# Second cross attention of a gated two-layer block on one core: banks, exponentials and fills laid out anew

## The chip, the cores and the metric

The kernel runs on one core of one Trainium2 chip. The metric is the device time of one execution in microseconds. TensorE (PE) multiplies matrices, with its weight loads (PEld) shown apart; VectorE (DVE) and ScalarE (ACT) read the products out of PSUM; GpSimd (POOL) copies within SBUF; SyncE (SP) issues the DMAs. Each engine works off its own queue in order, and semaphores tie the queues together. PSUM has eight banks of 128 partitions x 512 float32.

## The reference, cut to what matters

The program is a block of two layers: cross attention, a routed attention, a second cross attention, a mixture of experts, each added to `x` through a gate. The change touches the second cross attention alone:

```python
# x: 8 batches of 256 rows x 128; y = ctx_768: 8 batches of 1601 rows x 96
h, dh = 16, 8                                  # 16 heads of 8
q = (einsum('bld,ed->ble', x, Wq) + bq).reshape(b, l, h, dh)
kv = (einsum('bmc,ec->bme', y, Wkv) + bkv).reshape(b, m, h, 2 * dh)
k, v = kv[..., :dh], kv[..., dh:]
att = softmax(einsum('blhd,bmhd->blmh', q, k) / sqrt(dh), axis=2)
out = einsum('blmh,bmhd->blhd', att, v).reshape(b, l, 128)
return einsum('bld,ed->ble', out, Wo) + bo
```

## The kernel before

`narrow_attention` computes this stage. Its eight batches run one after the other: batch 0 written out, batches 1 to 6 as three turns of a loop with two batches in its body, batch 7 written out (`over`). In a batch there are eight **passes** (`NP`), one for each pair of heads; a pass's number is `p`. Four heads form a group, so a group serves an even and an odd pass (`g, h = divmod(p, 2)`). The 1601 keys are 13 **tiles** of 128, the last of 65 (`KT`); two tiles make a step `u`, of which a pass has seven (`STEPS`).

Queries and keys are kept as float16 in three parts (the value, its rounding error, and again), so that a product of 128 rows gives nearly float32 accuracy: `q16`, `k16`. The rows beyond hold the shift that softmax subtracts.

What TensorE does for one pass:

- **scores** (`score`, L1581): keys x queries of the two heads, one 128x512 product per tile, into the `scores` banks. Before, a step's two tiles fill a set of two banks, and there are two sets (`SETS`): four banks. ScalarE takes the exponential of a whole step at once, 1024 columns (L1666), into `prob`.
- **value products** (`attend`, L1597): values x probabilities, into the one bank `pacc`. Each tile and head is a product with 32 output rows, so four of them stand side by side in the array's four column groups. They are issued in three bursts: `ATTEND` says that steps 0 and 1 follow in slot 2, steps 2 and 3 in slot 4, and steps 4, 5 and 6 in slot 0 of the next pass. When a pass is done ScalarE copies `pacc` to `acc` (`keep_acc`, L1655).
- **fills**: small products beside, each into the next bank of the `helper` ring (`RING`, three banks), in an order that `items` writes out and that TensorE, ScalarE and VectorE all walk. A fill `f` waits until VectorE has freed fill `f - 3`. The kinds: `max` (L1519, 16 in a pass: scores of the pass after next, transposed, of which VectorE takes the maximum over 401 columns, L1731), `turn` (L1526, the shift of the next pass turned, which VectorE subtracts in `q16`, L1745), `project` (L1533, `acc` of the pass before turned upright, copied by L1751), `q` (L1494) and `k` (L1503), queries and one of four key chunks of the group after next, which ScalarE first copies as float16 (L1643) and VectorE then splits (L1713), `v` (L1509, three value tiles of the next batch), `turn_out` (L1541) and `output` (L1548), the batch's output, added to `x` by L1775.

In slot `u` TensorE issues the scores of step `u + 1`, then the bursts due, then the fills of the slot. ScalarE takes the exponential of step `u`, then the copies of the slot's fills. VectorE takes the fills in order. `na_` stands ahead of the tiles of this stage in the profile. `RING` is also used by the first cross attention, which the change leaves alone.

Of the kernel before, what the change touches and what calls it, by code (L numbers as in the profile page):

```python
# [23 lines left out]
P = 128  # L24
# [8 lines left out]
TB = S // P  # L33
# [1261 lines left out]
def narrow_attention(nc, A, x, xnT, bias, gate, ident, weights, *later):  # L1295
# [4 lines left out]

    MAXIMA = 2 * TB * NC
# [4 lines left out]
    PROBS = 7  # L1306
    ATTEND = {2: (0, 1), 4: (2, 3), 0: (4, 5, 6)}
    SETS = 2
# [35 lines left out]
    assert len(START) % RING == 0 and count(True, False) % RING == 0 and MIDDLE % RING == 0  # L1344
# [4 lines left out]
    def fill_of(p, it, first):  # L1349
# [8 lines left out]
        raise ValueError(it)  # L1358

# [10 lines left out]
    with ExitStack() as ctx:  # L1370
# [5 lines left out]
        kh = m.sb("kh", [P, RING, KCHUNK[0][1]], F16)  # L1376
# [6 lines left out]
        prob = m.sb("prob", [P, PROBS, 2, 2 * S])  # L1383
# [7 lines left out]
        scores = m.ps("scores", [P, SETS, 2, 2 * S])  # L1391
        helper = m.ps("helper", [P, RING, 512])
# [40 lines left out]
        with nc.Block() as block:  # L1433
# [52 lines left out]
            def _(pe):  # L1486
                def fill(f):
                    if not (isinstance(f, int) and f < RING):
                        pe.wait_ge(freed, f - RING + 1)
# [54 lines left out]
                def output(b, f, bank):  # L1544
                    pe.wait_ge(attnT_ready, b + 1)
                    fill(f)
                    for i in range(TB):
                        ins = pe.matmul(helper[:, bank, i * P:(i + 1) * P], attnT[:, i * P:(i + 1) * P],  # L1548
                                        wo[:, :], start=True, stop=True)
                    ins.then_inc(filled, 1)  # L1550

                def beside(it, b, par, f, bank):
# [16 lines left out]
                    else:  # L1569
                        output(b - 1, f, bank)  # L1570

                def score(b, p, u, shifted):
                    n = b * PER_BATCH + p * STEPS + u
                    if u == 0:
# [5 lines left out]
                    for i, t in enumerate(tiles(u)):  # L1580
                        ins = pe.matmul(scores[0:keys(t), (p + u) % SETS, i, :],  # L1581
                                        k16[:, group(p), t * P:t * P + keys(t)],
                                        q16[:, group(p), h:h + 2, :].rearrange("r j q -> r (j q)"),
                                        start=True, stop=True)
                    ins.then_inc(scores_ready, 1)

                def attend(b, p, u):
                    n = b * PER_BATCH + p * STEPS + u
# [4 lines left out]
                    pe.wait_ge(exp_done, n + 1)  # L1593
                    for i, t in enumerate(tiles(u)):
                        for j in range(2):
                            r = QD * (2 * i + j)
                            ins = pe.matmul(pacc[r:r + QD, 0:S], vst[0:keys(t), p % 2, t, j, :],  # L1597
                                            prob[0:keys(t), (p * STEPS + u) % PROBS, i, j * S:(j + 1) * S],
                                            start=(u == 0), stop=(t >= KT - 2))
                    ins.then_inc(pv_done, 1)  # L1600

                def batch(b, par, first, last):
# [696 lines left out]
```

## Time and profile before

| | us |
|---|---|
| median of 3 runs | 3604.67 |
| lowest, highest | 3600.89, 3610.59 |
| profiled execution | 3609.91 |
| its span | 3608.2 |
| mean granted TensorE clock in it | 0.941 of 2.4 GHz |

| engine | busy us | share of the span |
|---|---|---|
| TensorE products | 3236.5 | 90% |
| TensorE weight loads | 1785.4 | 49% |
| VectorE | 2635.6 | 73% |
| ScalarE | 1918.4 | 53% |
| GpSimd | 384.1 | 11% |

The second cross attention lies between about 2160 and 3200 us of the span. A merged row of the timeline ("x3") gives the start of the first of its instructions and the time to the end of the last; products are pipelined, so a row's end lies behind the start of the next one. What TensorE can do per unit of time is therefore read from start to start. In brackets behind a row stands the idle time of the engine before it, and who ended that.

### The profile page before, as it was taken

What the parts mean: (1) busy time and instruction counts of PE and PEld (TensorE: products, weight loads), DVE (VectorE), ACT (ScalarE), POOL (GpSimd) and SP (SyncE); (2) the same over time, 40 slices, a digit from 0 to 9 for tenths busy, and PEclk for the clock granted to TensorE, in tenths of its full rate; (3) what the DMA queues carried; (4) which work ended last, traced back from release to release, by engine and by line L of the source; (5) the groups of instructions that cost most, each with busy time, mean ns of one, the idle gap of its engine ahead of it and who ended that gap; (6) DMA issues with size and microseconds to landing.
All of it is one profiled execution on the core that took longest, in us unless ns stands there. A gap on an engine that the chain in (4) does not pass through costs nothing. (4 is left out here: it accounts for less than half of the span.)

```text
span 3608.2 us, 62110 instructions
## 1 busy us (share of the span) xinstructions
PE 3236.5 (90%) x18792; PEld 1785.4 (49%) x18792; DVE 2635.6 (73%) x5494; ACT 1918.4 (53%) x3051; POOL 384.1 (11%) x418
## 2 busy tenths in 40 slices
PE   3799999999999999989998976888888888869999
PEld 2255555555555555556766752333333333336666
DVE  4788888888888888567777766777677677754444
ACT  1277777777777778953333322555455455543222
POOL 1201010101010100012122211000000000032000
PEclk7699999999999999989988977999999999979999
DMA  3000000000000000000000002000000000000000
GB/s 104 24 1 15 1 15 1 15 1 13 2 13 4 8 1 1 0 1 1 0 0 0 0 8 97 8 8 2 8 8 8 2 8 1 1 1 1 1 0 12
DMA packets 7250, 35.42 MB, mean 10 GB/s; under 512 B 2140, under 2 KB 2505, under 8 KB 5818
## 3 DMA queue, kind: packets, MB, share of 16 engines
q1 hardware_dynamic: 7034, 32.75, 2.7%
q8 instruction: 111, 1.82, 0.2%
q14 instruction: 105, 0.85, 0.1%
HBM read 31.63 MB, written 1.05 MB: 9 GB/s over the span
## 5 line engine op out<-in xcount | busy, mean ns | idle before, releaser
L586 ACT ACTIVATE wa_prob<-wa_banks,wa_lift 128x512 f32<-128x512 f32 (+1 forms) x832 | 576.6, 693 | 289.7 <-DVE wa_prob_lo L660 193.6
L660 DVE TENSOR_TENSOR wa_prob_lo<-wa_prob,wa_prob_hi 128x512 f16<-128x512 f32 (+1 forms) x832 | 626.0, 754 | 100.3 <-ACT wa_prob_hi L586 99.4
L1731 DVE TENSOR_REDUCE na_mx<-na_helper 128x1 f32<-128x401 f32 x1024 | 521.5, 568 | 109.5 <-PE na_helper L1519 104.2
L586 ACT ACTIVATE wa_prob_hi<-wa_banks,wa_lift 128x512 f16<-128x512 f32 (+1 forms) x832 | 577.2, 694 | 0.0
L621 DVE TENSOR_REDUCE wa_mx<-wa_banks 128x401 f32 (+1 forms) x896 | 489.8, 570 | 75.4 <-PE wa_banks L439 73.7
L1666 ACT ACTIVATE na_prob<-na_scores 128x1024 f32<-128x1024 f32 (+1 forms) x448 | 409.0, 959 | 38.8 <-PE na_scores L1581 38.8
L457 PE MATMUL wa_banks<-wa_q_hi,wa_ctx_hi 97*128 (+3 forms) x832 | 320.4, 385 | 12.8 <-DMA wa_q_hi<-wa_shift 8.7
L1519 PE MATMUL na_helper<-na_k,na_q 128*128 128x401 f16 x1024 | 297.0, 343 | 36.2 <-DVE na_mx L1731 9.6
L467 PE MATMUL wa_pacc<-wa_prob_lo,wa_rows_hi 128*97 128x512 f16 (+1 forms) x832 | 317.4, 382 | 9.0 <-DVE wa_prob_lo L660 9.0
L520 PE MATMUL wa_pacc<-wa_prob_hi,wa_rows_hi 128*97 128x512 f16 (+1 forms) x832 | 320.7, 385 | 0.2
L458 PE MATMUL wa_banks<-wa_q_lo,wa_ctx_hi 96*128 (+3 forms) x832 | 318.9, 383 | 0.0
L459 PE MATMUL wa_banks<-wa_q_hi,wa_ctx_lo 96*128 (+3 forms) x832 | 317.1, 381 | 0.0
L522 PE MATMUL wa_pacc<-wa_prob_hi,wa_rows_lo 128*97 128x512 f16 (+1 forms) x832 | 316.9, 381 | 0.0
L439 PE MATMUL wa_banks<-wa_ctx_hi,wa_q_hi 96*128 96x401 f16 x896 | 268.3, 338 | 15.8 <-DVE wa_mx L621 12.3
L1581 PE MATMUL na_scores<-na_q,na_k 128*128 128x512 f16 (+1 forms) x832 | 254.7, 382 | 15.6 <-ACT na_prob L1666 8.7
L1597 PE MATMUL na_pacc<-na_prob,na_vst 128*32 128x256 f32 (+1 forms) x3328 | 235.1, 388 | 0.0
L1643 ACT ACTIVATE na_kh<-na_helper 128x400 f16<-128x400 f32 (+1 forms) x128 | 64.7, 506 | 301.2 <-PE na_helper L1503 301.1
L2061 ACT ACTIVATE ex_gelu<-ex_g,ew_e_b 128x512 f32<-128x512 f32 x144 | 98.9, 687 | 228.8 <-PE ex_g L1988 228.8
L1519 PEld LDWEIGHTS na_helper<-na_k,na_q 128*128 128x128 f16 x1024 | 90.6, 102 | 227.7 <-DVE na_mx L1731 140.8
L2129 DVE SCALAR_TENSOR_TENSOR ex_hidden<-ex_a,ew_e_b,ex_gelu 128x512 f32<-128x512 f32 x144 | 108.2, 751 | 111.4 <-ACT ex_gelu L2061 111.4
L1503 PE MATMUL na_helper<-na_ctxT,nw_n_wk 97*128 97x400 f32 (+1 forms) x256 | 121.4, 561 | 55.5 <-DMA na_ctxT<-ctxT 20.3
L1055 ACT ACTIVATE ra_prob<-ra_prob 128x520 f32<-128x520 f32 x64 | 40.8, 637 | 228.6 <-DVE ra_prob L1160 228.6
(242 smaller groups left out, 4894.0 us busy)
## 6 DMA issues: line engine op xcount, KB each, us to landing
wa_ctx_rows<-ctx_rows SPq DMA_DIRECT2D x8, 630.5 KB, 4.6
wa_ctxT<-ctxT SPq DMA_DIRECT2D x8, 606.6 KB
na_ctxT<-ctxT SPq DMA_DIRECT2D x8, 606.6 KB
ew_e_w<-e_w SPq DMA_DIRECT2D x1, 4608.0 KB
ew_e_w<-e_w SPq DMA_DIRECT2D x1, 2304.0 KB
all_x<-x SPq DMA_DIRECT2D x1, 1024.0 KB, 8.2
rw_r_wq<-r_wq SPq DMA_DIRECT2D x1, 1024.0 KB
rw_r_wk<-r_wk SPq DMA_DIRECT2D x1, 1024.0 KB
```

Source lines behind the costliest of these rows:

```text
L457: pe.matmul(out, ch[:, buf, kk], qh[:, buf, qq], start=True, stop=False)
L458: pe.matmul(out, ch[0:C, buf, kk], ql[0:C, buf, qq], start=False, stop=False)
L459: pe.matmul(out, cl[0:C, buf, kk], qh[0:C, buf, qq], start=False, stop=True).then_inc(scores_ready, 1)
L467: pe.matmul(pacc[0:C1, par, :], rh[ks, buf, t, :], prob_lo[ks, slot, :], start=False, stop=(t == KT - 1)).then_inc(pv_done, 1)
L520: pe.matmul(pacc[0:C1, par, :], rh[ks, buf, t, :], prob_hi[ks, slot, :], start=(t == 0), stop=False)
L522: pe.matmul(pacc[0:C1, par, :], rl[ks, buf, t, :], prob_hi[ks, slot, :], start=False, stop=False)
L586: ins = act.activation(out, scores[0:keys(t), score_slot(t, par), :], ACT.Exp, scale=UNSPLIT, bias=lift[0:keys(t), :])
L621: dve.tensor_reduce(mx[:, bass.ds(MAXIMA * p + k, 1)], helper[:, bank, 0:w], AX_X, ALU.max).then_inc(freed, 1)
L660: dve.tensor_tensor(prob_lo[ks, prob_slot(t), :], prob[ks, prob_slot(t, WRING), :], prob_hi[ks, prob_slot(t), :], ALU.subtract).then_inc(l ...
L1519: pe.matmul(helper[:, bank, 0:w], q16[:, group(p), 2 * (p % 2) + j, q * P:(q + 1) * P], k16[:, group(p), c0:c0 + w], start=True, stop=True ...
L1666: act.activation(prob[0:rows, (p * STEPS + u) % PROBS, 0:w, :], scores[0:rows, (p + u) % SETS, 0:w, :], ACT.Exp, scale=UNSPLIT).then_inc(e ...
L1731: dve.tensor_reduce(mx[:, p % 2, k:k + 1], helper[:, bank, 0:w], AX_X, ALU.max).then_inc(freed, 1)
```

## The change

The four score banks become three single ones (`SETS` = 3), each with one tile, and the bank that this frees goes to the helper ring (`BANKS` = 4). Exponentials are of 512 columns, one per tile. The score of tile `t + 2` is issued in the slot of tile `t`, behind the slot's first fill (`next_score`). The value products are issued step by step, two tiles at a time, in slots 2, 4, ..., 12 and 0. `prob` has one slot per tile of a pass. The fills are placed by tile (13 slots) in place of by step (7): `MAX_SLOTS` for the maxima, the others beside them; `output` is two fills of one product each in place of one fill of two. ScalarE copies `pacc` behind the exponential of tile 1 in place of step 0.

```diff
-    PROBS = 7
-    ATTEND = {2: (0, 1), 4: (2, 3), 0: (4, 5, 6)}
-    SETS = 2
+    PER_TILES = NP * KT
+    ATTEND = {2: (0,), 4: (1,), 6: (2,), 8: (3,), 10: (4,), 12: (5,), 0: (6,)}
+    SETS = 3
+    BANKS = 4
+    MAX_SLOTS = (0, 1, 2, 2, 3, 4, 5, 6, 6, 7, 8, 9, 10, 10, 11, 12)
...
-        slots = [[] for _ in range(STEPS)]
+        slots = [[] for _ in range(KT)]
+        if not (last and p >= NP - 2):
+            for k, t in enumerate(MAX_SLOTS):
+                slots[t].append(("max", p + 2, k))
         if not (last and p == NP - 1):
-            slots[1].append(("turn", p + 1, 0))
+            slots[2].append(("turn", p + 1, 0))
         if not (first and p == 0):
-            slots[2].append(("project", p - 1, 0))
+            slots[3].append(("project", p - 1, 0))
         if p == 0 and not first:
-            slots[4].append(("turn_out", 0, 0))
-            slots[6].append(("output", 0, 0))
-        if not (last and p >= NP - 2):
-            for k in range(MAXIMA):
-                slots[k * STEPS // MAXIMA].append(("max", p + 2, k))
+            slots[6].append(("turn_out", 0, 0))
+            for i in range(TB):
+                slots[10 + i].append(("output", 0, i))
         if not (last and g >= NG - 2):
-            for u, it in ((1, ("q", g + 2, 0)), (3, ("k", g + 2, 0)), (5, ("k", g + 2, 1))) if h == 0 else (
-                    (1, ("k", g + 2, 2)), (3, ("k", g + 2, 3))):
-                slots[u].append(it)
+            for t, it in ((1, ("q", g + 2, 0)), (5, ("k", g + 2, 0)), (9, ("k", g + 2, 1))) if h == 0 else (
+                    (1, ("k", g + 2, 2)), (5, ("k", g + 2, 3))):
+                slots[t].append(it)
         if p == NP - 1 and not last:
-            for u, j in zip((0, 2, 4, 5, 6), range(NV)):
-                slots[u].append(("v", 0, j))
+            for t, j in zip((2, 6, 7, 9, 11), range(NV)):
+                slots[t].append(("v", 0, j))
...
+    def score_bank(p, t):
+        return (p * KT + t) % SETS
+
+    def scored_ago(p, t):
+
+        return (PER_TILES + t - score_bank(0, t)) % SETS or SETS if p == 0 and t < SETS - 1 else SETS
...
-        prob = m.sb("prob", [P, PROBS, 2, 2 * S])
+        prob = m.sb("prob", [P, KT, 2 * S])
...
-        scores = m.ps("scores", [P, SETS, 2, 2 * S])
-        helper = m.ps("helper", [P, RING, 512])
+        scores = m.ps("scores", [P, SETS, 2 * S])
+        helper = m.ps("helper", [P, BANKS, 512])
...
-                    if not (isinstance(f, int) and f < RING):
-                        pe.wait_ge(freed, f - RING + 1)
+                    if not (isinstance(f, int) and f < BANKS):
+                        pe.wait_ge(freed, f - BANKS + 1)
...
-                        pe.wait_ge(exp_done, n - SETS + 1)
+                        pe.wait_ge(exp_done, n - scored_ago(p, t) + 1)
...
-                    pe.wait_ge(exp_done, n + 1)
+                    pe.wait_ge(exp_done, b * PER_TILES + p * KT + tiles(u)[-1] + 1)
...
+                def next_score(b, p, t, last, shifted):
+
+                    if t + 2 < KT:
+                        score(b, p, t + 2, 0)
+                    elif p + 1 < NP:
+                        score(b, p + 1, t + 2 - KT, shifted)
+                    elif not last:
+                        score(b + 1, 0, t + 2 - KT, shifted)
...
-                            for it in slot:
+                            for i, it in enumerate(slot):
+                                if i == 1:
+                                    next_score(b, p, t, last, base + turn_place)
                                 if it[0] == "turn":
                                     turn_place = k
-                                beside(it, b, par, base + k, k % RING)
+                                beside(it, b, par, base + k, k % BANKS)
                                 k += 1
+                            if len(slot) < 2:
+                                next_score(b, p, t, last, base + turn_place)
...
-                            act.activation(prob[0:rows, (p * STEPS + u) % PROBS, 0:w, :],
-                                           scores[0:rows, (p + u) % SETS, 0:w, :], ACT.Exp,
+                            act.activation(prob[0:keys(t), t, :], scores[0:keys(t), score_bank(p, t), :], ACT.Exp,
                                            scale=UNSPLIT).then_inc(exp_done, 1)
-                            if u == 0 and p > 0:
+                            if t == 1 and p > 0:
                                 keep_acc(b, p - 1)
```

## Rows read from the trace of the kernel before

**Rows 1.** The page: span, and busy us of each engine, share, instructions.

```profile
span 3608.2 us, 62110 instructions
PE 3236.5 (90%) x18792; PEld 1785.4 (49%) x18792; DVE 2635.6 (73%) x5494; ACT 1918.4 (53%) x3051; POOL 384.1 (11%) x418
```

**Rows 2.** Windows at batch 1's passes 0, 1, 2, 7: length, busy us, clock, DMA.

```profile
2341.77:2359.25 17.48, 14.53 (x101) 6.38 (x100) 12.83 (x29) 8.24 (x12) 2.08 (x5) 1.00 0.00 1
2359.25:2373.36 14.11, 12.89 (x94) 5.30 (x92) 10.53 (x22) 7.46 (x10) 0.41 (x1) 1.00 0.00 1
2373.36:2388.59 15.23, 13.57 (x95) 5.54 (x93) 11.04 (x23) 8.24 (x12) 1.98 (x5) 1.00 0.01 2
...
2447.38:2465.44 18.06, 16.26 (x119) 8.50 (x117) 13.29 (x27) 7.61 (x10) 0.40 (x1) 1.00 0.01 1
sum 123.67, PE 110.20 PEld 47.39 DVE 90.83 ACT 62.96 POOL 9.62; mean PE 13.77 PEld 5.92 DVE 11.35 ACT 7.87 POOL 1.20
```

**Rows 3.** Waits from 2464 to 2586 us: who, whom, us, times, longest.

```profile
PEld na_helper L1519 <- DVE na_mx L1731: 16.9, 42, 1.4
...
DVE na_k L1713 <- ACT na_kh L1643: 9.2, 16, 0.6
```

**Rows 4.** Timeline of an odd pass, TensorE: start, us, engine, line, tiles.

```profile
2482.82 0.69 PE L1519 MATMUL na_helper<-na_k,na_q 128*128 128x401 f16 x3
...
2483.35 0.59 PE L1581 MATMUL na_scores<-na_q,na_k 128*128 128x512 f16 x2
...
2483.83 0.44 PE L1526 MATMUL na_helper<-all_ident,na_mu 128*128 128x128 f32 x2
...
2484.32 0.83 PE L1519 MATMUL na_helper<-na_k,na_q 128*128 128x401 f16 x2
...
2485.78 0.94 PE L1503 MATMUL na_helper<-na_ctxT,nw_n_wk 97*128 97x400 f32 x2 [0.63 <-DVE na_q L1745]
...
2486.55 0.60 PE L1581 MATMUL na_scores<-na_q,na_k 128*128 128x512 f16 x2
...
2487.08 0.59 PEld L1597 LDWEIGHTS na_pacc<-na_prob,na_vst 128*32 128x32 f32 x16 [0.42 <-issue]
2487.08 1.07 PE L1597 MATMUL na_pacc<-na_prob,na_vst 128*32 128x256 f32 x16
...
2488.08 0.62 PE L1533 MATMUL na_helper<-nw_n_fold,na_acc 128*128 128x18 f32 x4
...
2488.55 0.50 PE L1519 MATMUL na_helper<-na_k,na_q 128*128 128x401 f16 x2
...
2495.50 1.49 PE L1597 MATMUL na_pacc<-na_prob,na_vst 128*32 128x256 f32 x20
...
2496.92 0.28 PEld L1519 LDWEIGHTS na_helper<-na_k,na_q 128*128 128x128 f16 x3 [0.41 <-issue]
```

**Rows 5.** The same pass: ScalarE, VectorE, and a weight load that waits.

```profile
2484.86 0.86 DVE L1745 SCALAR_TENSOR_TENSOR na_q<-na_helper,na_q 32x256 f16<-32x256 f32 x2
2485.75 1.06 DVE L1731 TENSOR_REDUCE na_mx<-na_helper 128x1 f32<-128x401 f32 x2
...
2486.75 0.50 ACT L1643 ACTIVATE na_kh<-na_helper 128x400 f16<-128x400 f32 x1 [2.52 <-PE na_helper L1503]
...
2487.29 0.63 DVE L1713 SCALAR_TENSOR_TENSOR na_k<-na_kh,nw_n_lows,na_helper 128x400 f16<-128x400 f16 x1 [0.48 <-ACT na_kh L1643]
...
2490.03 0.10 PEld L1519 LDWEIGHTS na_helper<-na_k,na_q 128*128 128x128 f16 x1 [0.39 <-DVE na_mx L1731]
```

**Rows 6.** Exponentials on ScalarE: a step of 1024 and the short 512; two of 1024.

```profile
2479.86 1.49 ACT L1666 ACTIVATE na_prob<-na_scores 65x512 f32<-65x512 f32 x2
...
2487.15 1.94 ACT L1666 ACTIVATE na_prob<-na_scores 128x1024 f32<-128x1024 f32 x2
```

**Rows 7.** Windows at the last batch's passes 5 and 6, columns as above.

```profile
3166.84:3178.30 11.46, 11.05 (x89) 4.47 (x88) 9.27 (x20) 6.90 (x8) 0.41 (x1) 1.00 0.01 1
3178.30:3186.86 8.56, 7.56 (x73) 3.14 (x72) 1.05 (x3) 6.57 (x8) 0.40 (x1) 1.00 0.00 1
```

More of the change, by code:

```diff
@@ L1343, in narrow_attention @@
     AHEAD_FILLS = len(START) + count(True, False) - MIDDLE
-    assert len(START) % RING == 0 and count(True, False) % RING == 0 and MIDDLE % RING == 0
+    assert len(START) % BANKS == 0 and count(True, False) % BANKS == 0 and MIDDLE % BANKS == 0
     def fill_base(b, first):
@@ L1542, in turn_out, with output @@
                     ins.then_inc(filled, 1)
-                def output(b, f, bank):
-                    pe.wait_ge(attnT_ready, b + 1)
+                def output(b, i, f, bank):
+                    if i == 0:
+                        pe.wait_ge(attnT_ready, b + 1)
                     fill(f)
[L1547 to L1550, printed above, removed]
+                    pe.matmul(helper[:, bank, 0:P], attnT[:, i * P:(i + 1) * P], wo[:, :],
+                              start=True, stop=True).then_inc(filled, 1)
                 def beside(it, b, par, f, bank):
@@ L1569, in beside, with score @@
                     else:
[L1570 to L1574, printed above, removed]
+                        output(b - 1, k, f, bank)
+                def score(b, p, t, shifted):
+                    n = b * PER_TILES + p * KT + t
+                    if t == 0:
                         pe.wait_ge(freed, shifted + 1)
                     if not (isinstance(n, int) and n < SETS):
-                        pe.wait_ge(exp_done, n - SETS + 1)
+                        pe.wait_ge(exp_done, n - scored_ago(p, t) + 1)
                     h = 2 * (p % 2)
[L1580 to L1585, printed above, removed]
+                    pe.matmul(scores[0:keys(t), score_bank(p, t), :], k16[:, group(p), t * P:t * P + keys(t)],
+                              q16[:, group(p), h:h + 2, :].rearrange("r j q -> r (j q)"),
+                              start=True, stop=True).then_inc(scores_ready, 1)
                 def attend(b, p, u):
-                    n = b * PER_BATCH + p * STEPS + u
                     if u == 0:
@@ L1626, in batch @@
                             attend(b, NP - 1, v)
-                        project(b, NP - 1, base + k, k % RING)
-                        turn_out(b, base + k + 1, (k + 1) % RING)
-                        output(b, base + k + 2, (k + 2) % RING)
+                        project(b, NP - 1, base + k, k % BANKS)
+                        turn_out(b, base + k + 1, (k + 1) % BANKS)
+                        for i in range(TB):
+                            output(b, i, base + k + 2 + i, (k + 2 + i) % BANKS)
                 pe.wait_ge(w_ready, 4)
@@ L1633, in _ @@
                 for f, it in enumerate(START):
-                    beside(it, 0, 1 if it[0] == "v" else 0, f, f % RING)
-                score(0, 0, 0, START.index(("turn", 0, 0)))
+                    beside(it, 0, 1 if it[0] == "v" else 0, f, f % BANKS)
+                for t in range(2):
+                    score(0, 0, t, START.index(("turn", 0, 0)))
                 over(pe, batch)
@@ L1659, in batch @@
                     for p in range(NP):
[L1660 to L1667 removed]
+                        for t, slot in enumerate(items(p, first, last)):
+                            act.wait_ge(scores_ready, b * PER_TILES + p * KT + t + 1)
+                            if t % 2 == 0 and not (first and p == 0):
+                                act.wait_ge(pv_done, b * PER_BATCH + (p - 1) * STEPS + t // 2 + 1)
+                            act.activation(prob[0:keys(t), t, :], scores[0:keys(t), score_bank(p, t), :], ACT.Exp,
                                            scale=UNSPLIT).then_inc(exp_done, 1)
[L1669 removed]
+                            if t == 1 and p > 0:
                                 keep_acc(b, p - 1)
[L1671 removed]
+                            elif t == 1 and not first:
                                 keep_acc(b - 1, NP - 1)
@@ L1768, in keep_attnT, with add_out @@
                     dve.sem_inc(attnT_ready, 1)
-                def add_out(b, f, bank):
+                def add_out(b, i, f, bank):
+                    xt = x[:, TB * b + i, :]
                     dve.wait_ge(x_biased, 1)
                     dve.wait_ge(filled, f + 1)
-                    for i in range(TB):
-                        xt = x[:, TB * b + i, :]
-                        ins = dve.tensor_tensor(xt, xt, helper[:, bank, i * P:(i + 1) * P], ALU.add)
-                        ins.then_inc(out_step if i == 0 else freed, 1)
+                    dve.tensor_tensor(xt, xt, helper[:, bank, 0:P], ALU.add).then_inc(freed, 1)
                 def beside(it, b, f, bank):
```

50 lines of the change are left out of this document (19 added, 31 removed).

## The prediction

> **What bounds the kernel now.** I read the page first: TensorE is busy for 90% of the span and no other engine for more than 73% [rows 1]. That says where to look, but not how much of the TensorE time is work. So the second view is the table of windows, cut at the passes (one pass is one pair of heads) of one batch of the second cross attention, the only stage that the diff touches. There are four kinds: pass 0 (queries, two key chunks, and the last batch's output) 17.48 us, the odd passes 1, 3 and 5 (two key chunks) 14.11, the even passes 2, 4 and 6 (queries, two key chunks) 15.23 (pass 2; the three together 45.80, by the sum), pass 7 (with the values of the next batch) 18.06; together 123.67 us. The granted clock is 1.00 in all of them, which is 2.4 GHz [rows 2]. VectorE is busy 10.53 of 14.11 us in an odd pass, ScalarE 7.46 [rows 2]: nobody is full, so two engines take turns. The table of waits names the pair: weight loads of the maxima wait for the reductions that free helper banks, and the key splits wait for ScalarE's copies [rows 3].
>
> The third view, the timeline of one odd pass, gives TensorE's work as start-to-start distances where nothing waits [rows 4]: three maxima 2482.82 to 2483.35, so 0.17 each; two scores 0.43, so 0.215 each; the key chunk 2485.78 to 2486.55 = 0.77; the projection 2488.08 to 2488.55 = 0.47; the two transposes of the shift about 0.27 (their 0.44 less the 0.17 by which every merged row outlasts the next start). The value products come in three bursts. The first score of the pair at 2486.55 ends its neighbour at 2486.98, the burst starts at 2487.08 and the next full-array work at 2488.08: 0.10 ahead and 1.00 for four tiles (16 records). The burst of five tiles (20 records) takes 1.42 [rows 4]. Sixteen records are two rounds of the four column groups, twenty are three, so a round is 0.42 and 0.16 is paid once per burst. Sum of an odd pass: 16 x 0.17 + 13 x 0.215 + 2 x 0.77 + 0.47 + 0.27 + three bursts (0.30 + 1.00 + 1.00 + 1.42 = 3.72) = 11.5. It lasts 14.1, so **2.6 us of it is TensorE waiting**. The biggest pieces are seen directly: the key chunk at 2485.78 after maxima that began at 2484.32, and 0.39 before the load of 0.10 of each maximum in a run, VectorE's pace of 0.49 per reduction [rows 4, 5]. For the other kinds I add the differences of TensorE's busy time [rows 2]: work 13.1 in pass 0, 12.2 in even passes, 14.9 in pass 7; waits 4.3, 3.0 and 3.2. A batch has 24.4 us of waits.
>
> **The change, part by part.** *Bursts.* Seven bursts in place of three, each one round: 0.10 + 0.16 + 0.42 = 0.68. Rounds stay seven, so four more times 0.26 = **1.04 us of added TensorE work per pass**, 8.3 per batch. No trace row shows a burst of one round. The bounds: 0.16 if only the run-out at the end is paid (the entry hidden behind a wait for a bank), and 0.83 if both idle times of the weight loader beside a burst, 0.42 and 0.41 [rows 4], are lost time. I take 0.26, since most of the 0.42 lies under the streaming of the score before it, and the 0.41 under the burst's last round. The Trainium skill, "TensorEngine Tiling (Array Packing)", Key Properties, says that changing the tiling mode (and not just the tile) drains the TensorE; it gives no price. The trace agrees that there is a pause on each side of a burst; the rule speaks against this edit and stands behind the second rival.
>
> *Banks and order.* Scores give up one of four PSUM banks, the helper ring gets a fourth. TensorE may now be four fills ahead of VectorE, and fills come nearly one per tile, with a score and every second time a burst between. I went through an odd pass with the durations above. TensorE, tiles 0 to 12: 1.07, 1.16, 1.51, 0.87, 1.07, 1.16, 1.24, 0.38, 1.07, 0.38, 1.24, 0.38, 1.07 = 12.6. VectorE: 16 reductions at 0.49, the shift 0.89, two splits of 0.63 and small copies [rows 5], 10.5 in all [rows 2]. What can still stop TensorE is the key chunk, whose bank comes free only 2.14 us after it starts (start 2485.78, ScalarE's copy at 2486.75, VectorE's split 2487.29 to 2487.92) [rows 4, 5], with everything behind it in VectorE's order waiting. Behind the chunk of tile 1 TensorE has a burst, a maximum, a score, a maximum and the transposes, 2.3 us with the chunk, before it needs that bank again with the fourth fill after it. With three banks it had two fills. So that wait goes; left are about 0.15 at the projection (VectorE is late after the shift), 0.05 at the second chunk, and 0.2 at the burst of tile 8, whose exponentials are queued on ScalarE behind the copy of the key chunk. That is 0.4 per odd pass. Even passes have the query chain in tile 1 and a third such chain in tile 9, 0.9. In pass 0 VectorE also normalises the output, 1.7. Pass 7 has four more long fills but VectorE with 13.3 [rows 2] stays below TensorE's 15.9: 0.6.
>
> *Exponentials.* Thirteen of 512 columns for six of 1024 and one of 512. Two of 1024 take 1.94 and 1024 with the short 512 takes 1.49 [rows 6], so 0.92 and 0.47 to 0.57 each: 6.1 to 7.4 per pass for 6.0, on an engine that has 6.6 us of slack in an odd pass [rows 2]. Hidden, at up to 1.4 us should that slack go. A wait is added in ScalarE's order: the copy of the accumulator now follows the second exponential, behind it the third; its burst is the first TensorE work of the pass, so nobody waits for long.
>
> *The rest with one answer.* The output projection as two fills: the same two products. The transposes, projections and key chunks move by less than two tiles. The DMA of the next context hangs on the same fill. The jump back at the end of the loop and its pause stay. The prologue (48 fills, VectorE at its own pace) may gain 1 us, which I don't count.
>
> *Sum.* Waits before, less added work, less waits left: pass 0 4.3 - 1.04 - 1.7 = 1.6; odd 2.6 - 1.04 - 0.4 = 1.15, three of them; even 3.0 - 1.04 - 0.9 = 1.1, three; pass 7 3.2 - 1.04 - 0.6 = 1.55. A batch gains 9.9. Six middle batches: 59. The first, without an output in pass 0: 9.3. In the last batch passes 0 to 3 give 5; passes 4 and 5 have no key chunk, 11.46 us now with 1.5 of waits, and gain nothing; the two last have no maxima, and 8.56 us with 7.56 of TensorE [rows 7] against 8.3 of work after: nothing. Total **73 us**. The profiled execution took 3609.9, that is 5.2 above the median of 3604.7; the same step from the median gives **3532**.
>
> **The rivals.** *VectorE's order keeps half of the waits.* It is 10.5 of 12.6 us busy and must stand still at each key chunk until ScalarE has copied it; the hand walk has the lag behind TensorE at three or four fills for half of the pass. For it: of the batch's waits those for reductions recur most often [rows 3]. Against it: from tile 6 on a pair of tiles asks VectorE for 0.98 to 1.47 and TensorE for 1.45 to 1.62, so the lag shrinks. Half of 24.4 left: gain 24.4 - 12.2 - 8.3 = 3.9 per batch, times 7.4 batches' worth, 29 us: 3576.
>
> *The switch between full array and column groups is dear* (the other side). The place: the 32 extra bursts of a batch. It decides from a price of (24.4 - 6.1) / 32 = 0.57 us per extra burst; there the change does nothing. At the upper bound of 0.83 it loses 26.6 - 18.3 = 8.3 per batch, 61 us: 3666. For it: 0.42 and 0.41 of idle loader at every burst, and a round alone has no second round to cover its loads. Against it: the lengths of the two kinds of burst, which leave 0.16.
>
> *More than forecast.* No wait is left: 16 per batch, 119 us, 3486. The key chunk's chain speaks against it.
>
> **How the numbers follow.** The forecast (45 to 111 us gained) 0.55; half of the waits stay (15 to 45) 0.22; more than 111 0.03; within 0.3%, which is 11 us and about what a measurement of this kernel can tell from no change, 0.07, from a switch price near 0.5 to 0.65; slower 0.13. Faster is thus 0.80. The range goes from 111 us gained to the poor end of the half case, 15: 3494 to 3590, which holds 0.78 to 0.8.
>
> **What would show it.** Right: odd passes near 13.0 us, even ones near 14.1, a batch near 114, loads of maxima with few waits, seven bursts per pass with the next full-array work 0.58 after each starts. Wrong in the first way: the waits for reductions and splits keep more than 10 us of a batch, with passes near 13.7. Wrong in the second: passes of 14 us or more with TensorE's starts 0.8 or more apart around each burst and no semaphore named. A stop of ScalarE's chain would be seen as scores or bursts that wait for exponentials for more than 0.5 us per pass.

## The result, and the profile after

The changed kernel takes 3495.3 us (median of 4 runs, 3490.5 to 3496.7) against 3604.6: a ratio of 0.9693, interval 0.9676 to 0.971. That is 109 us or 3.1% less, where 73 us were forecast; the time lies at the low edge of the range, 3494 to 3590, and that it lies inside by 1 us is luck. The direction came as forecast, the size was half as large again, and the reason held in part.

The page of after (span; busy us of each engine, share of the span, instructions):

```profile
span 3494.9 us, 63114 instructions
...
PE 3208.5 (92%) x18792; PEld 1757.8 (50%) x18792; DVE 2629.1 (75%) x5494; ACT 1959.2 (56%) x3435; POOL 383.6 (11%) x418
```

Beside [rows 1]: the instructions of the other engines are the same in number. ScalarE has 384 more and 41 us more of busy time, and the kernel is faster all the same. TensorE is busy for 92% in place of 90, which tells little. The windows tell more. After, at passes 0, 1, 2 and 7 of batch 1, with the sum of all eight, columns as in [rows 2]:

```profile
2323.22:2338.13 14.91, 14.35 (x101) 6.01 (x99) 12.57 (x30) 8.87 (x19) 1.99 (x5) 1.00 0.01 2
2338.13:2350.77 12.64, 12.64 (x93) 4.82 (x91) 10.46 (x23) 8.15 (x17) 0.41 (x1) 1.00 0.00 1
2350.77:2364.47 13.70, 13.35 (x95) 5.20 (x93) 10.84 (x24) 8.69 (x19) 1.99 (x5) 1.00 0.01 1
...
2417.22:2433.12 15.90, 15.70 (x119) 8.44 (x117) 13.07 (x27) 8.36 (x17) 0.40 (x1) 1.00 0.00 1
sum 109.90, PE 107.99 PEld 44.48 DVE 89.59 ACT 67.75 POOL 9.58; mean PE 13.50 PEld 5.56 DVE 11.20 ACT 8.47 POOL 1.20
```

| us per pass | before | after | gained | forecast gain |
|---|---|---|---|---|
| pass 0 | 17.48 | 14.91 | 2.57 | 1.6 |
| odd (pass 1) | 14.11 | 12.64 | 1.47 | 1.15 |
| even (pass 2) | 15.23 | 13.70 | 1.53 | 1.1 |
| pass 7 | 18.06 | 15.90 | 2.16 | 1.55 |
| batch | 123.67 | 109.90 | 13.8 | 9.9 |

In an odd pass the profile shows TensorE busy from end to end: 12.64 of 12.64. (The ends of products are modelled, so stops of a few tenths don't show in this column; `changed_narrow`, below, finds some 0.45 of them.) The clock is 1.00 as before, so it explains nothing in these passes. The odd pass in the timeline, TensorE alone, columns as in [rows 4]:

```profile
2338.92 0.84 PE L1514 MATMUL na_helper<-na_ctxT,nw_n_wk 97*128 97x400 f32 x2
...
2339.69 0.64 PE L1603 MATMUL na_pacc<-na_prob,na_vst 128*32 128x256 f32 x8
...
2340.26 0.34 PE L1530 MATMUL na_helper<-na_k,na_q 128*128 128x401 f16 x1
...
2340.83 0.38 PE L1537 MATMUL na_helper<-all_ident,na_mu 128*128 128x128 f32 x2
...
2341.05 0.33 PE L1530 MATMUL na_helper<-na_k,na_q 128*128 128x401 f16 x1
...
2343.57 0.30 PEld L1514 LDWEIGHTS na_helper<-na_ctxT,nw_n_wk 97*128 97x128 f32 x2 [0.43 <-DVE na_mx L1744]
2343.58 0.94 PE L1514 MATMUL na_helper<-na_ctxT,nw_n_wk 97*128 97x400 f32 x2
...
2344.45 0.64 PE L1603 MATMUL na_pacc<-na_prob,na_vst 128*32 128x256 f32 x8
...
2349.91 0.38 PE L1590 MATMUL na_scores<-na_q,na_k 128*128 128x512 f16 x1
...
2350.22 0.62 PE L1603 MATMUL na_pacc<-na_prob,na_vst 65*32 65x256 f32 x4
...
2350.77 0.10 PEld L1530 LDWEIGHTS na_helper<-na_k,na_q 128*128 128x128 f16 x1 [0.41 <-DVE na_mx L1744]
```

Read the bursts first. The burst at 2339.69 is followed by full-array work at 2340.26, 0.57 later, where the prediction named 0.58. Ahead of the one at 2350.22 stands a score at 2349.91: 0.31, that is its 0.215 and 0.10. So an extra burst costs 0.57 and 0.10 less the 0.42 of its round, 0.25, where 0.26 was taken, and the loader's idle 0.41 beside it adds nothing to that. Then read the key chunks: 2338.92 to the burst 0.77, and the one that waited for its bank, 2343.58 to its burst, 0.87. Each has 0.10 of a burst's entry in it. So a chunk that flows takes about 0.67, and one that was stopped 0.77. The prediction's 0.77 came from a row that had been stopped [rows 4].

The waits of the same batch of after, columns as in [rows 3]:

```profile
ACT na_kh L1658 <- PE na_helper L1514: 29.4, 16, 2.6
...
PEld na_helper L1530 <- DVE na_mx L1744: 16.1, 39, 0.4
...
PEld na_pacc L1603 <- ACT na_prob L1680: 6.3, 17, 0.4
...
DVE na_mx L1744 <- PE na_helper L1530: 4.0, 15, 0.4
...
PE na_helper L1530 <- DVE na_qc L1718: 0.4, 2, 0.2
```

This view misleads by itself: loader waits for reductions are 16.1, beside 16.9 before [rows 3], though some 22 us of waiting are gone. Longest is now 0.4 (1.4 before). In the trace of the batch these loads stand directly behind a burst, as in the last line of the timeline: they are the loader's idle time beside it, and the next product still starts 0.57 after the burst. TensorE's own waits are the rows of PE, not PEld.

**Where the 109 us came from.** From the first fill to the last copy of values the stage takes 1013.2 us before and 904.9 after: 108.3 less. (The two profiled spans differ by 113.3; 4.7 of that lies ahead of the stage, in work that the diff doesn't touch.) The prologue, up to the first copy of values, takes 46.5 and 46.6: nothing. 7.4 batches' worth at 13.8 are 102. The jump back at the end of the loop added 5.6 and 5.7 us to a batch, and now 3.2 and 4.4: 3.7 saved. Passes 4 and 5 of the last batch take 10.83 us in place of 11.46 each [rows 7]: 1.3. Together 107.

In the loop's share the clock differs too. The 5.6 us from the last copy of values on, at one jump before (with the burst behind it) and at two after, columns as in [rows 2]:

```profile
2588.60:2594.20 5.60, 3.69 (x23) 1.13 (x24) 0.00 (x0) 0.00 (x0) 0.40 (x1) 0.57 0.02 6
```

```profile
2591.47 2.78 PE L1597 MATMUL na_pacc<-na_prob,na_vst 128*32 128x256 f32 x20
```

```profile
2542.68:2548.28 5.60, 2.96 (x22) 1.21 (x22) 1.80 (x4) 2.31 (x6) 0.40 (x1) 1.00 0.04 10
2765.44:2771.04 5.60, 2.74 (x11) 1.20 (x10) 1.90 (x4) 1.47 (x3) 0.40 (x1) 0.83 0.04 10
```

Before, TensorE stands idle for 3.28 us at this jump (3.52 at the other), and its granted clock falls to the lower level, 1.2 GHz, for most of the stretch: the burst of five tiles behind it takes 2.78 us where it takes 1.49 [rows 4]. After, TensorE stands for 2.64 us at the first jump and the clock stays at 1.00, which adds 3.2 us, and for 2.86 at the second, where it falls for a part, which adds 4.4.

### The profile page after: what moved, and what is told of

Its sections match the earlier page's. It is cut to its first block and busy times, and to the rows that moved or that the text cites. A ratio compares the mean times of both kernels' runs of the same rounds, so it can differ in the third digit from the quotient of the medians.

```text
span 3494.9 us, 63114 instructions
## 1 busy us (share of the span) xinstructions
PE 3208.5 (92%) x18792; PEld 1757.8 (50%) x18792; DVE 2629.1 (75%) x5494; ACT 1959.2 (56%) x3435; POOL 383.6 (11%) x418
## 5 line engine op out<-in xcount | busy, mean ns | idle before, releaser
L1744 DVE TENSOR_REDUCE na_mx<-na_helper 128x1 f32<-128x401 f32 x1024 | 533.4, 568 | 52.5 <-PE na_helper L1530 39.2
L1680 ACT ACTIVATE na_prob<-na_scores 128x512 f32<-128x512 f32 (+1 forms) x832 | 443.4, 601 | 81.9 <-PE na_scores L1590 78.0
L1530 PE MATMUL na_helper<-na_k,na_q 128*128 128x401 f16 x1024 | 332.3, 342 | 7.2 <-DVE na_qc L1718 1.6
L1590 PE MATMUL na_scores<-na_q,na_k 128*128 128x512 f16 (+1 forms) x832 | 315.4, 381 | 0.0
L1603 PE MATMUL na_pacc<-na_prob,na_vst 128*32 128x256 f32 (+1 forms) x3328 | 285.8, 392 | 5.6 <-ACT na_prob L1680 5.5
L1530 PEld LDWEIGHTS na_helper<-na_k,na_q 128*128 128x128 f16 x1024 | 99.2, 97 | 253.0 <-DVE na_mx L1744 128.0
L439 PEld LDWEIGHTS wa_banks<-wa_ctx_hi,wa_q_hi 96*128 (+1 forms) x896 | 86.5, 97 | 141.3 <-DVE wa_mx L621 42.9
```

The source lines that it names most:

```text
L439: pe.matmul(helper[:, bank, 0:w], qh[0:C, buf, bass.ds((4 * p + k // NC) * P, P)], ch[0:C, buf, c0:c0 + w], start=True, stop=True).then_in ...
L1530: pe.matmul(helper[:, bank, 0:w], q16[:, group(p), 2 * (p % 2) + j, q * P:(q + 1) * P], k16[:, group(p), c0:c0 + w], start=True, stop=True ...
L1680: act.activation(prob[0:keys(t), t, :], scores[0:keys(t), score_bank(p, t), :], ACT.Exp, scale=UNSPLIT).then_inc(exp_done, 1)
L1744: dve.tensor_reduce(mx[:, p % 2, k:k + 1], helper[:, bank, 0:w], AX_X, ALU.max).then_inc(freed, 1)
```

## Experiments

The prediction's own theory is that the fourth helper bank takes the wait at the key chunks away and that the extra bursts are a price paid beside it. The rivals that the result suggested: the place of the fills does it, or the bursts themselves do it, as work that lies where TensorE would wait.

For one measure of all kernels I use a batch without the loop's jump, less TensorE's work in it. That work is 105.3 with seven bursts (the batch of `changed_narrow`, below, with TensorE busy in 104.8 of it) and, by 0.26 for each of 32 bursts, 97.0 with three. Both are estimates and a little high, if anything, so the waits in the last column are a little low. Differences in us below are of medians; taken by the ratios some of them are up to 10 us smaller.

| kernel | us | ratio, interval | bursts | batch | work | waits |
|---|---|---|---|---|---|---|
| before | 3604.6 | 1 | 3 | 123.6 | 97.0 | 26.6 |
| before_seven_bursts | 3572.5 | 0.9932, 0.9911 to 0.9953 | 7 | 120.3 | 105.3 | 15.0 |
| steps_three_bursts | 3544.3 | 0.9836, 0.9813 to 0.9859 | 3 | 115.5 | 97.0 | 18.5 |
| fills_by_step | 3611.4 | 1.0013, 0.9996 to 1.0031 | 7 | 125.0 | 105.3 | 19.7 |
| ring_of_three | 3537.9 | 0.9812, 0.9785 to 0.9838 | 7 | 114.9 | 105.3 | 9.6 |
| three_bursts | 3522.0 | 0.977, 0.9754 to 0.9786 | 3 | 112.2 | 97.0 | 15.2 |
| four_bursts | 3525.9 | 0.9778, 0.9761 to 0.9794 | 4 | 113.1 | 99.1 | 14.0 |
| late_long | 3510.7 | 0.9745, 0.972 to 0.9771 | 4 | 111.2 | 99.1 | 12.1 |
| bursts_behind_keys | 3496.6 | 0.9713, 0.9668 to 0.9758 | 4 | 109.2 | 99.1 | 10.1 |
| five_bursts | 3469.6 | 0.965, 0.9609 to 0.969 | 5 | 106.6 | 101.1 | 5.5 |
| seven_bursts_later | 3499.3 | 0.9727, 0.9686 to 0.9767 | 7 | 110.3 | 105.3 | 5.0 |
| after | 3495.3 | 0.9693, 0.9676 to 0.971 | 7 | 109.8 | 105.3 | 4.5 |

### The fourth bank taken away: ring_of_three

```diff
-    BANKS = 4
+    BANKS = 3
```

(With three banks the fills of a batch must be a multiple of three, so the output is one fill of two products again, as before.)

> The changed kernel with three helper banks in place of four (the eighth bank is unused; the output projection is again one fill of two products, so that the counts fit a ring of three). Theory 1, the fourth bank is what covers the chain of a key chunk: TensorE needs the bank of a chunk again with the third fill after it, 1.99 us after its start, and has it at 2.2; the shift and the projection behind it then wait too. About 0.6 us at the chunk or query of tile 1, 0.25 at those of tiles 5 and 9, 8 us per batch, 58 in all: about 3550 (3535 to 3570). Theory 2, the placing of the fills tile by tile does it and the bank is spare: within 10 us of the changed kernel's 3495.

The window of one batch and its waits:

```profile
2342.88:2457.74 114.86, 111.20 (x770) 43.76 (x769) 90.70 (x191) 68.71 (x137) 9.53 (x25) 1.00 0.02 7
...
PEld na_helper L1529 <- DVE na_mx L1743: 18.6, 46, 0.6
...
PEld na_helper L1536 <- DVE na_qc L1717: 3.1, 4, 0.9
```

In this layout the bank is worth 5.0 us per batch, 43 of the 109. The time lies in the first theory's range, near its low end, and the wait is where that theory put it: L1536 are the transposes of the shift, whose weight loads now wait for the bank of the queries of tile 1. But with three banks more than half of the gain is there. "With three banks it had two fills. So that wait goes" names one part of it.

### The place of the fills taken away: fills_by_step

Four banks, single exponentials and seven bursts stay; the fills stand together at every second tile, as in the kernel before.

```diff
-            for k, t in enumerate(MAX_SLOTS):
-                slots[t].append(("max", p + 2, k))
+            for k in range(MAXIMA):
+                slots[2 * (k * STEPS // MAXIMA)].append(("max", p + 2, k))
...
-            for t, it in ((1, ("q", g + 2, 0)), (5, ("k", g + 2, 0)), (9, ("k", g + 2, 1))) if h == 0 else (
-                    (1, ("k", g + 2, 2)), (5, ("k", g + 2, 3))):
-                slots[t].append(it)
+            for u, it in ((1, ("q", g + 2, 0)), (3, ("k", g + 2, 0)), (5, ("k", g + 2, 1))) if h == 0 else (
+                    (1, ("k", g + 2, 2)), (3, ("k", g + 2, 3))):
+                slots[2 * u].append(it)
```

> The changed kernel with its fills in the old slots: each step's fills stand together in the even tile of that step, the odd tiles have none. Four helper banks, single score banks and seven bursts stay. Theory 2, the placing matters: runs of two and three maxima with the shift or a key chunk behind them go at VectorE's pace of 0.49 each again, about 40% of the old waits come back, 10 us per batch in place of 2: about 3555 (3530 to 3580). Theory 1, the fourth bank alone covers it: 3495 to 3505.

```profile
2355.84:2480.88 125.04, 105.98 (x770) 43.97 (x769) 92.40 (x192) 69.54 (x137) 9.67 (x24) 1.00 0.02 6
...
PEld na_pacc L1603 <- ACT na_prob L1680: 33.4, 27, 1.8
...
PE na_pacc L1603 <- ACT na_prob L1680: 18.9, 20, 1.3
DVE na_mx L1744 <- PE na_helper L1530: 15.7, 36, 0.8
```

The whole gain is gone; neither theory had that. The waits name a place that neither had either: bursts wait for exponentials, up to 1.8 us at a time, and meanwhile VectorE waits for fills that stand behind the burst in TensorE's queue. A tile without fills is 0.2 us of TensorE, and ScalarE needs 0.5 for it.

### The same with three bursts: steps_three_bursts

To see whether banks and exponentials do harm by themselves, the bursts of the kernel before were put into the last one. (The scores' new order, two tiles ahead, and the output in two fills stay too.)

```diff
-    ATTEND = {2: (0,), 4: (1,), 6: (2,), 8: (3,), 10: (4,), 12: (5,), 0: (6,)}
+    ATTEND = {4: (0, 1), 8: (2, 3), 0: (4, 5, 6)}
```

> The changed kernel's banks and exponentials alone: three single score banks, four helper banks, exponentials of 512 columns, but three bursts and the fills together by step as in the kernel before (tiles 0 to 3 at tile 4, 4 to 7 at tile 8, 8 to 12 at tile 0). Theory A, the fourth helper bank covers part of the chunks' chain: 3560 to 3590. Theory C, the banks are worth nothing without the placing: 3600 to 3640.

```profile
PE na_pacc L1603 <- ACT na_prob L1680: 6.4, 16, 0.7
```

It is faster than both said: banks, single exponentials and the scores' order together give 60 us; which of the three does it wasn't tried. Against `fills_by_step` the seven bursts cost 67 us, which over 256 extra bursts is 0.26 each, the price forecast. That is the price less what they cover, and by the table the waits are about equal, 18.5 and 19.7. They are not the same waits: TensorE's own waits of bursts for exponentials are 6.4 here and 18.9 there. So in this layout more bursts bring about as many waits as they cover.

### Three bursts in the changed kernel: three_bursts, four_bursts

The diff of `three_bursts` is the one just shown, made in the changed kernel; `four_bursts` has `{4: (0, 1), 8: (2, 3), 12: (4, 5), 0: (6,)}`.

> The changed kernel with the old three bursts: tiles 0 to 3 at tile 4, 4 to 7 at tile 8, 8 to 12 at tile 0 of the next pass. Theory 1: four bursts fewer, 1.04 us per pass, 65 us: about 3431. Rival, the long bursts (1.1 and 1.5 us) leave VectorE without fills, and what is saved in switching comes back as waits: 3480 to 3500, or more.

> The changed kernel with four bursts of value products per pass in place of seven: tiles 0 to 3 at tile 4, 4 to 7 at tile 8, 8 to 11 at tile 12, the last at tile 0 of the next pass. Theory 1, after the change TensorE's work is the bound and each extra burst costs 0.26 us: three fewer in each of 62 full passes, 48 us less: about 3447. Rival, a burst of two rounds (1.1 us) leaves VectorE without fills and the waits come back: 3495 or more.

Both times the rival's time holds: with less work the kernel is slower by 27 and 31 us. Its reason doesn't: VectorE waits for fills no longer than after the change, 3.8 us per batch in `three_bursts` beside 4.0. Of `three_bursts` a batch, some of its waits, and its timeline in one pass, around the transposes of tile 2 and the key chunk of tile 5:

```profile
2332.64:2444.80 112.16, 101.81 (x770) 50.70 (x769) 89.53 (x191) 66.46 (x137) 9.54 (x24) 1.00 0.02 7
...
ACT na_kh L1658 <- PE na_helper L1514: 31.7, 16, 2.8
...
PEld na_scores L1590 <- ACT na_prob L1680: 8.0, 15, 0.8
...
DVE na_mx L1744 <- PE na_helper L1530: 3.8, 10, 0.8
...
PE na_scores L1590 <- ACT na_prob L1680: 3.2, 9, 0.4
PE na_helper L1530 <- DVE na_qc L1718: 3.2, 4, 0.9
...
PE na_helper L1530 <- DVE na_k L1726: 2.0, 4, 0.5
```

```profile
2346.78 0.38 PE L1537 MATMUL na_helper<-all_ident,na_mu 128*128 128x128 f32 x2
...
2347.92 0.34 PE L1530 MATMUL na_helper<-na_k,na_q 128*128 128x401 f16 x1 [0.76 <-DVE na_qc L1718]
...
2351.06 0.84 PE L1514 MATMUL na_helper<-na_ctxT,nw_n_wk 97*128 97x401 f32 x2
...
2351.74 0.33 PE L1530 MATMUL na_helper<-na_k,na_q 128*128 128x401 f16 x1
...
2351.94 0.51 ACT L1658 ACTIVATE na_kh<-na_helper 128x401 f16<-128x401 f32 x1 [2.65 <-PE na_helper L1514]
...
2352.34 2.06 ACT L1680 ACTIVATE na_prob<-na_scores 128x512 f32<-128x512 f32 x4
...
2352.98 0.10 PEld L1590 LDWEIGHTS na_scores<-na_q,na_k 128*128 128x128 f16 x1 [0.76 <-ACT na_prob L1680]
2352.98 0.39 PE L1590 MATMUL na_scores<-na_q,na_k 128*128 128x512 f16 x1 [0.36 <-ACT na_prob L1680]
```

Two waits have come back. The first is for a helper bank: the product behind the transposes of tile 2 is the fourth fill after the queries or the chunk of tile 1, so it needs their bank again, and TensorE stands until VectorE has freed it. From 2346.78 to 2347.92 are 1.14 us, where the two transposes take 0.22. By TensorE's own rows this is 3.2 us per batch behind queries and 2.0 behind chunks; after the change it is 0.4 and none. It is the very wait that the prediction let the fourth bank take away: the bank is there, and without the burst at tile 2 the wait is there too.

The second is in ScalarE's queue: the copy of the chunk stands ahead of the exponentials, and ScalarE had waited 2.65 us for the chunk's product to copy. Then four exponentials follow, 2.06 us together, and the score at 2352.98, two tiles behind the chunk, waits for its bank: 3.2 us per batch by TensorE's own row. ScalarE waits for its chunks nearly as long after the change (29.4 us per batch beside 31.7), but there a burst stands between the chunk and that score. The chunk at 2351.06 flows, by the way: 0.68 to the next start.

### Seven bursts in the kernel before: before_seven_bursts

```diff
-    ATTEND = {2: (0, 1), 4: (2, 3), 0: (4, 5, 6)}
+    ATTEND = {1: (0,), 2: (1,), 3: (2,), 4: (3,), 5: (4,), 6: (5,), 0: (6,)}
```

> The kernel before with its value products in seven bursts, one per step, a slot after the step's scores; banks, exponentials and fills as before. Theory 1, an extra burst adds its 0.26 us wherever it stands: 1.04 us per pass, 64 passes: about 3670. Theory 2, a burst is work that needs no helper bank and no exponential that is late, so it covers a wait: the pieces fall into the 2.6 us of waits per pass, and the time stays within 25 us of 3605.

```profile
2329.17:2449.46 120.29, 111.75 (x770) 42.79 (x768) 92.18 (x192) 62.94 (x89) 9.65 (x24) 1.00 0.02 6
...
PEld na_helper L1519 <- DVE na_mx L1731: 10.6, 27, 0.4
```

This edit alone, which the prediction had as a pure cost of 8.3 us per batch, makes the old kernel 0.7% faster, some 25 us: the second theory's way, and by the medians (32 us) a little more than it allowed. Waits for reductions fall from 16.9 to 10.6 and their longest from 1.4 to 0.4 [rows 3]. By the table 11.6 of waits are covered for 8.3 of work, 3.3 net, which over 7.4 batches is 24.

### Which bursts pay: seven_bursts_later, bursts_behind_keys, five_bursts, late_long

```diff
-    ATTEND = {2: (0,), 4: (1,), 6: (2,), 8: (3,), 10: (4,), 12: (5,), 0: (6,)}
+    ATTEND = {3: (0,), 5: (1,), 7: (2,), 9: (3,), 11: (4,), 12: (5,), 0: (6,)}   # seven_bursts_later
+    ATTEND = {2: (0,), 6: (1, 2), 10: (3, 4), 0: (5, 6)}                         # bursts_behind_keys
+    ATTEND = {2: (0,), 4: (1,), 6: (2,), 10: (3, 4), 0: (5, 6)}                  # five_bursts
+    ATTEND = {2: (0,), 4: (1,), 8: (2, 3), 0: (4, 5, 6)}                         # late_long
```

> The changed kernel with the same seven bursts, each but the last two one tile later (tiles 3, 5, 7, 9, 11, 12 and 0 in place of 2, 4, 6, 8, 10, 12 and 0), so that no burst stands directly behind the key chunks and queries of tiles 1, 5 and 9. TensorE's work is the same. Theory 2, the burst behind the chunk covers the chunk's way over ScalarE and VectorE: without it the scores and fills behind the chunk wait, some 0.4 us at each of a batch's 20 chunks and queries, 8 us per batch: about 3555 (3530 to 3580). Theory 1, only the number of bursts and their length count: within 10 us of 3495.

> The changed kernel with four bursts: steps 0 at tile 2, 1 and 2 at tile 6, 3 and 4 at tile 10, 5 and 6 at tile 0 of the next pass, so that one stands behind each tile that can have a key chunk or the queries. Theory 2, these are the places that matter: most of the switching of three bursts, 0.78 us per pass, is saved, and some waits come back between tiles 2 and 6: 3450 to 3480. Theory 1, bursts of two rounds leave VectorE dry as in the run with four bursts elsewhere: about 3525.

> The changed kernel with five bursts: step 0 at tile 2, 1 at tile 4, 2 at tile 6, 3 and 4 at tile 10, 5 and 6 at tile 0 of the next pass. Theory 2, a burst behind each chunk and one in the dense stretch of tiles 2 to 5: two switches fewer, 0.52 us per pass, 32 us: about 3465. Theory 1, the two long bursts cost as they did in the other runs: 3500 to 3525.

> The changed kernel with four bursts: steps 0 at tile 2, 1 at tile 4, 2 and 3 at tile 8, 4 to 6 at tile 0 of the next pass. Theory A, the dense stretch of tiles 1 to 5 needs single bursts, since VectorE falls behind there, and the long ones stand where it has caught up: three switches fewer, 48 us, of which some 15 come back: about 3462, below five bursts' 3470. Theory B, where a burst is long, exponentials or fills run out behind it, wherever it stands: 3490 to 3525, as in the other runs with four bursts.

`seven_bursts_later` moves every burst but the last two by one tile, so none follows a chunk directly, and loses little, 4 us by the medians and 0.5 per batch, as the first theory said: a burst need not stand directly behind its chunk. At tiles 3 and 7 it still stands ahead of the fill that needs the bank of tile 1 and of the score that waited in `three_bursts`. `bursts_behind_keys` comes between the two theories, with four bursts in place of `four_bursts`' four and 29 us less, so it isn't their number either. `late_long` keeps the bursts of `five_bursts` at tiles 2 and 4 and puts one at tile 8 in place of those at 6 and 10: 41 us more, in the second theory's range. With the burst at tile 2 the wait for the bank of tile 1 stays away, and the scores' wait is back, as in `three_bursts`:

```profile
PEld na_scores L1590 <- ACT na_prob L1680: 8.0, 15, 0.8
```

In `five_bursts` it is 2.6:

```profile
2330.18:2436.80 106.62, 104.83 (x770) 46.85 (x769) 89.27 (x191) 67.79 (x137) 9.51 (x24) 1.00 0.02 7
...
PEld na_helper L1530 <- DVE na_mx L1744: 11.9, 30, 0.4
...
PEld na_scores L1590 <- ACT na_prob L1680: 2.6, 12, 0.2
```

`five_bursts` beats both kernels and comes near its second theory's 3465. Against the change it is 26 us less by the medians, 24 by the batches (3.2 over 7.4) and 16 by the ratios, whose intervals touch; all its runs (3468.7 to 3479.0) lie under all of the change's. The table's last column is the reading: from three bursts to five 9.7 us of waits go for 4.2 of work, from five to seven 1.0 for another 4.2.

### VectorE's load taken away: three_bursts_narrow, changed_narrow

```diff
-                    dve.tensor_reduce(mx[:, p % 2, k:k + 1], helper[:, bank, 0:w], AX_X, ALU.max).then_inc(freed, 1)
+                    dve.tensor_reduce(mx[:, p % 2, k:k + 1], helper[:, bank, 0:P], AX_X, ALU.max).then_inc(freed, 1)
```

> The changed kernel with three bursts, and with each maximum taken over the first 128 of its 401 columns (the rest is left out), so that VectorE has about 0.28 us less per reduction, 36 us per batch. Theory A, VectorE's walk in order (busy 90 us of the 112 of a batch with three bursts, and 14 more standing for copies of chunks and queries) is the second bound, and its lag is what TensorE waits for: 9 of the 13 us of waits per batch go, about 3455 (3440 to 3470). Theory B, the waits are scores behind a chunk that wait for exponentials queued on ScalarE behind the chunk's copy: within 15 us of 3522.

> The changed kernel with its seven bursts, and with each maximum taken over the first 128 of its 401 columns (the rest is left out): VectorE has 36 us less per batch. Both theories: TensorE has 107.6 us of work in the 109.9 us of a batch, so no more than 2.3 us per batch can go, 17 in all: 3478 to 3495. If the time falls by more, the work of TensorE as summed is too large.

The maxima are taken over 128 of the 401 columns in both, three bursts in the first and seven in the second. They took 3485.8 us (0.9663, 0.9638 to 0.9687) and 3457.7 us (0.9575, 0.9543 to 0.9608). A batch of each, `three_bursts_narrow` first:

```profile
2332.92:2442.33 109.41, 100.11 (x770) 51.17 (x769) 57.15 (x191) 66.34 (x137) 9.54 (x24) 1.00 0.02 7
...
PE na_scores L1590 <- ACT na_prob L1680: 3.2, 9, 0.4
PE na_helper L1530 <- DVE na_qc L1718: 3.2, 4, 0.9
```

```profile
2326.71:2431.99 105.28, 104.82 (x770) 45.78 (x769) 57.66 (x191) 67.60 (x137) 9.53 (x25) 1.00 0.02 7
```

VectorE falls by 32 us in both, and both times lie outside what was expected. With three bursts 36 us go, between the two theories (52 to 82 were one's, at most 15 the other's), and the batch gives only 2.75 of VectorE's 32. The waits that `three_bursts` brought back stay to the digit, 3.2 at the scores and 3.2 behind the queries, so they are the order of the queues and not VectorE's load. With seven bursts 38 us go where at most 17 were expected: by that expectation's own words the work of TensorE as summed is too large. The batch gives 4.5, and then TensorE is busy in all but 0.46 of 105.28. I take that as the floor for seven bursts; it is 2.2 below the 107.5 of work that the prediction summed. About 7 us of each kernel's gain lie in the prologue, 46.6 to 39.4.

## Why the prediction was right, and where it was not

The step that failed is the sizing of the waits, at both ends: those before were put at 24.4 us per batch and are 26.6, those left at 6.1 and are 4.5, and the pause at the loop's jump was put at no change and fell. Beside it the reason failed in part, since bursts were booked as a cost alone. One by one:

- **What bounds the kernel**: right. It was TensorE waiting in turns, and the waits went: 26.6 us per batch to 4.5.
- **The added work**, 1.04 per pass: right. The next full-array work comes 0.57 after a burst starts (0.58 named), and `fills_by_step` against `steps_three_bursts` gives 0.26 per burst in time. The dear switch, the rival on the slow side, is thereby out.
- **TensorE's work per pass**: the first mis-sized term. Summed for after: 12.55 odd (11.5 + 1.04), 13.24 even, 14.2 pass 0, 15.94 pass 7, together 107.5. The passes of `changed_narrow` take 12.19, 13.14, 13.75 and 15.44. The key chunk was costed from a row behind a wait, 0.77 where it flows in 0.68, at two per pass; the two transposes are 0.22 (2340.83 to 2341.05) where 0.27 stood. What is too much in the work is too little in the waits: they were 26.6, not 24.4.
- **The waits left**: the second. 6.1 per batch forecast, 4.5 measured: odd passes 0.45 (0.4 forecast, right), even 0.56 (0.9), pass 0 1.16 (1.7), pass 7 0.46 (0.6).
- These two, 3.8 per batch over 7.4 batches, are 28 of the missing 36 us. 3.7 more is the loop's: "The jump back at the end of the loop and its pause stay", but TensorE stood shorter there and its clock fell once in place of twice; and 1.3 is passes 4 and 5 of the last batch, put at nothing.
- **VectorE's order keeps half**: wrong as a forecast of size, but VectorE is indeed close behind: narrower reductions give 4.5 us per batch. (The work in the table is taken from that run, so this being all that is left is no second proof.)
- **The exponentials**: right. Four take 2.06 us, and ScalarE is busy for 8.15 us of an odd pass in place of 7.46: 0.69 more, within the 1.4 allowed, on an engine that isn't full.
- **The reason**: half right. "So that wait goes", by the fourth bank, carries 43 of 109 us. The larger error of reasoning is that the bursts were booked as a cost alone. They are also the work that TensorE does while a helper bank or an exponential comes round: alone in the old kernel they gain some 25 us, and with the old three the changed kernel loses 27. The walk did count the burst of tile 2 among the 2.3 us behind the chunk of tile 1, and the text then gave that wait to the bank alone; `three_bursts` has the bank and the wait.
- **More than forecast**, "no wait is left", 3486 us at 0.03: it came nearest in time, though 4.5 us of waits per batch are left. It was too unlikely by my own sum, because its 16 per batch rested on the 24.4.
- **The signs**: the seven bursts and the 0.58 came as named, the passes lower (12.64 for 13.0, 13.70 for 14.1). Two signs were set on rows of the loader and say little: its waits for reductions stayed at 16.1, and bursts wait on it for exponentials for 6.3 us per batch, 0.8 per pass where 0.5 was to show a stop of ScalarE's chain. TensorE's own rows show 1.2 us per batch for reductions and none for those bursts.

**What stays open.** The parts don't add up: bursts gain some 25 us in the old kernel, 27 in the new one, and cost 67 with fills by step. In the last case the trace shows bursts that wait for exponentials; why the old kernel, whose fills stand together too, has so little of it wasn't tried. Nor was it tried why TensorE stands shorter at the loop's jump, nor what banks, exponentials and the scores' order are worth one by one.

## To carry to other kernels

Cost an instruction from a row that flowed: a key chunk that began behind a wait took 0.10 longer here. An error in the work is an equal and opposite error in the waits, which is where the gain is. Work that is split into more pieces has a price (here 0.26 us a piece) and a use, as cover where another engine's round trip would show; count both, and look for the number at which the next piece covers less than it costs (here five, not seven). What a piece covers depends on what stands behind it: the burst at tile 2 covers a bank, those at 6 and 10 an exponential. Single tiles on one engine want single fills beside them: banks and exponentials, then bursts, then places made 60, nothing and 109 us in all as they were added one after the other, so measure a layout as a whole.

## What the hardware showed beside

- The switch between full-array products and column groups costs about 0.10 us on the way in and 0.15 to 0.16 at the end, whether a burst has one, two or three rounds (0.57, 1.00 and 1.42 to the next start). The Trainium skill, "TensorEngine Tiling (Array Packing)", Key Properties, says that changing the tiling mode drains the TensorE. The trace agrees in that there is a pause on each side of a burst.
- A weight loader that stands idle for 0.41 beside a burst, with a reduction named as its releaser, cost nothing that shows: the next product starts 0.57 after the burst, as it does in `changed_narrow`, and no row of TensorE shows a stop there.
- The pause at the loop's jump back isn't a constant of the loop: 5.6 and 5.7 us before, 3.2 and 4.4 after, with the same two batches in its body. What differs with it is how long TensorE stands (3.28 and 3.52 us before, 2.64 and 2.86 after) and whether its granted clock then falls (0.57 in the stretch shown before; 1.00 and 0.83 after).
